# Joining the q and k projections of a transformer block into one matmul of 256 columns

**Profile.** One profiled execution on the slowest core, in us unless ns is written; L12 is line 12 of the kernel. 1 busy time (PEld: TensorE's weight loads), 2 busy tenths in 40 slices (PEclk: granted clock), 3 DMA queues, 4 the chain that ended last, 5 costly groups with the idle time before them and its releaser, 6 DMA issues.

```text
span 213.1 us, 4626 instructions
## 1 busy us (share of the span) xinstructions
PE 188.3 (88%) x1476; PEld 169.1 (79%) x1476; DVE 175.8 (82%) x546; ACT 132.8 (62%) x256; POOL 113.6 (53%) x145
## 2 busy tenths in 40 slices
PE   0285987998999999999999999999999999999751
PEld 0184975988988989897989788979898999898650
DVE  4988889997889898999899989987778866467894
ACT  2034677776577868776978687866777673564301
POOL 5177644691496639338943794386566643001241
PEclk9999999999999999999999999999999999999998
DMA  3523311001100200021002100210021003000111
GB/s 105 88 98 104 96 34 22 0 5 28 25 3 0 49 3 0 0 54 49 0 0 49 49 0 0 48 50 5 0 49 52 0 2 98 3 0 3 49 49 49
DMA packets 5184, 7.02 MB, mean 33 GB/s; under 512 B 944, under 2 KB 2224, under 8 KB 5168
## 3 DMA queue, kind: packets, MB, share of 16 engines
q1 hardware_dynamic: 5168, 6.82, 12.1%
HBM read 2.62 MB, written 2.10 MB: 22 GB/s over the span
## 4 chain that ended last, share of the span: by engine, by line
PE 56%; DVE 25%; issue 8%; ACT 3%; DMA 3%; SPq 2%; POOL 2%; DVEq 1%; ACTq 0%; POOLq 0%
PE ST L985 10%; PE M L992 8%; PE OB L985 7%; PE SM L940 6%; PE ST L972 5%; PE ST L973 5%; DVE f_amax L758 3%; DMA X<-in_L_attn_x 3%; DVE f_xs L771 2%; DVE f_y L805 2%; PE M L1056 2%; DVE f_scale L760 2%; PE SM L1014 2%; DVE f_stats L686 2%; PE M L1110 2%
## 5 line engine op out<-in xcount | busy, mean ns | idle before, releaser
L663 DVE TENSOR_REDUCE q_lo<-SM 128x1 fp32r<-128x512 f32 x64 | 42.7, 686 | 10.0 <-PE SM L940 9.6
L456 ACT ACTIVATE PT<-ST 128x512 f32<-128x512 f32 x64 | 34.7, 594 | 12.7 <-PE ST L973 12.6
L372 POOL TENSOR_TENSOR f_rstd<-f_var,half_pow 128x4 f32<-128x4 f32 x16 | 16.5, 1033 | 38.3 <-DVE f_var L694 38.3
L985 PE MATMUL ST<-V,PT 128*128 128x66 f32 (+1 forms) x256 | 32.2, 275 | 0.5 <-ACT PT L456 0.5
L985 PEld LDWEIGHTS OB<-V,PT 128*128 128x128 f32 x256 | 31.2, 192 | 1.8 <-issue 0.6
L985 PE MATMUL OB<-V,PT 128*128 128x66 f32 (+1 forms) x256 | 32.4, 274 | 0.0
L985 PEld LDWEIGHTS ST<-V,PT 128*128 128x128 f32 x256 | 30.9, 191 | 1.0 <-ACT PT L456 0.6
L940 PE MATMUL SM<-AK,AQ 128*128 128x512 f32 x64 | 28.9, 459 | 1.0 <-DVE q_lo L663 0.9
L992 PE MATMUL M<-w_qkv,xnT 128*128 128x128 f32 x192 | 27.9, 282 | 0.7 <-ACT xnT L497 0.7
L972 PE MATMUL ST<-AQ,AK 128*128 128x512 f32 x64 | 27.6, 432 | 0.0
L992 PEld LDWEIGHTS M<-w_qkv,xnT 128*128 128x128 f32 x192 | 24.4, 191 | 1.5 <-ACT xnT L497 1.1
(11 more groups left out here) (134 smaller groups left out, 397.1 us busy)
## 6 DMA issues: line engine op xcount, KB each, us to landing
X<-in_L_attn_x SPq DMA_DIRECT2D x8, 256.0 KB, 2.6
BK<-AK SPq DMA_DIRECT2D x16, 128.0 KB, 2.2
out<-X SPq DMA_DIRECT2D x7, 256.0 KB, 2.0
out<-X SPq DMA_DIRECT2D x2, 128.0 KB, 1.8
rhs_sb<-in_L_ffn_rhs SPq DMA_DIRECT2D x1, 64.0 KB, 2.4
w_qkv<-in_L_attn_Wq SPq DMA_DIRECT2D x1, 64.0 KB, 2.1
w_qkv<-in_L_attn_Wk SPq DMA_DIRECT2D x1, 64.0 KB, 2.1
w_qkv<-in_L_attn_Wv SPq DMA_DIRECT2D x1, 64.0 KB, 1.9
```

What stands on the lines that cost most here:

```text
L372: g.tensor_tensor(rstd[:, n0:n1], var[:, n0:n1], half_pow[:, n0:n1], ALU.pow).then_inc(rstd_ok, 1)
L456: a.activation(PT[h][:, kt, :], ST[kt % 2][:, :], ACT.Exp, scale=SCALE).then_inc(exp_ok[h], 1)
L663: v.tensor_reduce(q_lo[:, h, qt, HD:HD + 1], SM[qt % 2][:, :], AX.X, ALU.max, negate=True).then_inc(max_ok[h], 1)
L985: last = t_.matmul(OB[h][:, qt * VW:(qt + 1) * VW], PT[h][:, kt, qt * P:(qt + 1) * P], V[:, bass.ds(b * NT + kt, 1), h, :].rearrange("p t ...
```

**Old kernel.**

| | before |
|---|---|
| time, median of 3 runs | 216.55 us (216.05 to 217.23) |
| profiled execution, span | 213.1 us |
| TensorE matmul busy | 188.3 us (88%), 1476 instructions |
| VectorE busy | 175.8 us (82%), 546 instructions |
| ScalarE busy | 132.8 us (62%) |
| GpSimd busy | 113.6 us (53%) |
| chain that ended last | PE 56%, DVE 25%, issue 8%, ACT 3%, DMA 3% |

**Task.**

```python
def attn(x):                                   # x: [8, 512, 128]
    q = (x @ Wq + bq).reshape(B, T, H, HD).transpose(0, 2, 1, 3)
    k = (x @ Wk + bk).reshape(B, T, H, HD).transpose(0, 2, 1, 3)
    v = (x @ Wv + bv).reshape(B, T, H, HD).transpose(0, 2, 1, 3)
    q_spatial, k_spatial = nrope(q[..., 32:]), nrope(k[..., 32:])   # rotary, upper half of a head
    q, k = concat(q[..., :32], q_spatial), concat(k[..., :32], k_spatial)
    attn = softmax(q @ k.T / sqrt(64))
    return (attn @ v).transpose(0, 2, 1, 3).reshape(B, T, E) @ Wo + bo

def ffn(x):
    s, r = absmax(x, rows) / 127, absmax(rhs, columns) / 127
    return (round(x / s) @ round(rhs / r)) * s * r

x = x + 0.5 * ffn(layernorm(x))
x = x + attn(layernorm(x))
x = x + 0.5 * ffn(layernorm(x))
```

**Change tried.** Each token tile now has one matmul with the weights of q and k side by side, 256 columns. Bank M0 takes q and k of token tiles 0 and 1, bank M1 those of tiles 2 and 3. A bias addition covers one bank, so two tiles of both q and k, and writes them to the same places of qk as before. The rotation of q, and that of k, waits for both additions. The places of the two groups of matmuls and of the two additions in the engines' programs stay.

```diff
@@ -168,8 +168,8 @@
         a_xn_ok = sem("a_xn_ok")
         a_xnTp = sem("a_xnTp"); xnT_ok = sem("xnT_ok")
 
-        x1c_ok = sem("x1c_ok"); q_ps = sem("q_ps"); k_ps = sem("k_ps"); v_ps = sem("v_ps")
-        q_ok = sem("q_ok"); k_ok = sem("k_ok"); v_ok = sem("v_ok")
+        x1c_ok = sem("x1c_ok"); qk_ps = [sem(f"qk_ps{j}") for j in range(2)]; v_ps = sem("v_ps")
+        qk_ok = [sem(f"qk_ok{j}") for j in range(2)]; v_ok = sem("v_ok")
         rope_m = [sem("rope_mq"), sem("rope_mk")]; rope_ok = [sem("rope_q"), sem("rope_k")]
         qhi_ok = sem("qhi_ok"); qlo_ok = sem("qlo_ok"); khi_ok = sem("khi_ok"); klo_ok = sem("klo_ok")
         aq_ps = [sem(f"aq_ps{h}") for h in range(H)]; ak_ps = [sem(f"ak_ps{h}") for h in range(H)]
@@ -313,7 +313,8 @@
             v2 = v.rearrange("p n (s c) -> p n s c", s=2)
             sin_v = sin2[:, :, :, :, :].rearrange("p t h s c -> p (t h) s c")
 
-            eng.wait_ge((q_ok, k_ok)[i], cnt("B", s))
+            eng.wait_ge(qk_ok[0], cnt("B", s))
+            eng.wait_ge(qk_ok[1], cnt("B", s))
             if isinstance(s, int) and s == -1:
                 eng.wait_ge(k_pool, 13)
             g.tensor_tensor(rope_c[:, i], v, cos2[:, :, :, :, :].rearrange("p t h s c -> p (t h) (s c)"), ALU.mult).then_inc(m_ok, 1)
@@ -740,14 +741,15 @@
             def shift_e(s):
                 shift(f_shift, f_mv, f_rstd, NT, fe_rstd_ok, fe_shift_ok, f_xn_e, cnt("D", s))
 
-            def add_bias(s, i):
-
-                dve.wait_ge((q_ps, k_ps)[i], cnt("B", s))
-                after(dve, (True, (qlo_ok, klo_ok)[i], prev("B", s)))
+            def add_bias(s, j):
+
+                dve.wait_ge(qk_ps[j], cnt("B", s))
+                after(dve, (True, qlo_ok, prev("B", s)))
+                after(dve, (True, klo_ok, prev("B", s)))
                 if isinstance(s, int) and s == -1:
                     dve.wait_ge(ld_w3, 16 * 8)
-                v.tensor_tensor(qk[:, i, :, :], (M0, M1)[i][:, :].rearrange("p (t e) -> p t e", t=NT),
-                                b_qk[:, i, :].unsqueeze(1).broadcast_to([P, NT, E]), ALU.add).then_inc((q_ok, k_ok)[i], 1)
+                v.tensor_tensor(qk[:, :, 2 * j:2 * j + 2, :], (M0, M1)[j][:, :].rearrange("p (t i e) -> p i t e", t=2, i=2),
+                                b_qk[:, :, :].unsqueeze(2).broadcast_to([P, 2, 2, E]), ALU.add).then_inc(qk_ok[j], 1)
 
             def row_scales(s):
 
@@ -948,7 +950,7 @@
                     after(pe, (runs("D", s), oT_ok, cnt("D", s)), (isinstance(s, int) and s == 0, f_y_a, 2),
                           (runs("A", s - 1), f_y_a, prev("A", s)))
                 else:
-                    after(pe, (runs("B", s), q_ok, cnt("B", s)), (True, v_ok, cnt("C", s)))
+                    after(pe, (runs("B", s), qk_ok[0], cnt("B", s)), (True, v_ok, cnt("C", s)))
                 for qt in range(NT):
                     last = t_.transpose((M2, M0)[h][0:HD + 1, qt * P:(qt + 1) * P].bitcast(F32R), q_lo[:, h, qt, :], ident_r[:, :])
                 last.then_inc(bq_ps[h], 1)
@@ -987,11 +989,12 @@
                 if qt == NT - 1:
                     last.then_inc(pv_ps[h], 1)
 
-            def project(i, bank, ok, tiles=range(NT)):
-                for t in tiles:
-                    last = t_.matmul(bank[:, t * E:(t + 1) * E], xnT[:, t * P:(t + 1) * P], w_qkv[:, i, :], start=True, stop=True)
-                if tiles[-1] == NT - 1:
-                    last.then_inc(ok, 1)
+            def project_qk_tiles(j):
+
+                for t in range(2):
+                    last = t_.matmul((M0, M1)[j][:, t * 2 * E:(t + 1) * 2 * E], xnT[:, (2 * j + t) * P:(2 * j + t + 1) * P],
+                                     w_qkv[:, 0:2, :].rearrange("p i e -> p (i e)"), start=True, stop=True)
+                last.then_inc(qk_ps[j], 1)
 
             def q_operand(s, h):
 
@@ -1030,20 +1033,23 @@
                     last = t_.transpose(M1[:, t * P:(t + 1) * P], a_xn[:, t, :], ident[:, :])
                 last.then_inc(a_xnTp, 1)
 
-            def project_q(s):
+            def project_first(s):
 
                 pe.wait_ge(xnT_ok, cnt("B", s))
                 if isinstance(s, int) and s == -1:
                     pe.wait_ge(ld_w3, 16 * 8)
                     pe.wait_ge(k_dve, K_C_OUT)
                 after(pe, (True, v_ok, prev("B", s)))
-                project(0, M0, q_ps)
+                project_qk_tiles(0)
 
             def project_v(s, tiles):
 
                 if tiles[0] == 0:
-                    after(pe, (runs("C", s), bq_ok[1], cnt("C", s)), (True, q_ok, cnt("B", s)))
-                project(2, M0, v_ps, tiles)
+                    after(pe, (runs("C", s), bq_ok[1], cnt("C", s)), (True, qk_ok[0], cnt("B", s)))
+                for t in tiles:
+                    last = t_.matmul(M0[:, t * E:(t + 1) * E], xnT[:, t * P:(t + 1) * P], w_qkv[:, 2, :], start=True, stop=True)
+                if tiles[-1] == NT - 1:
+                    last.then_inc(v_ps, 1)
 
             def project_o(s, tiles):
 
@@ -1116,11 +1122,11 @@
                 if last_scores:
                     keep_clock(4, M1)
                 if B:
-                    project_q(s)
+                    project_first(s)
                 if C:
                     q_low(s, 0)
                 if B:
-                    project(1, M1, k_ps)
+                    project_qk_tiles(1)
                 if C:
                     score_for_max(s, 1, 0)
                     if last_scores:
@@ -1192,10 +1198,10 @@
             score_for_max(0, 1, 1)
             transpose_xn(0)
             scores(0, 0, (0, 1))
-            project_q(0)
+            project_first(0)
             ffn_transpose(-1)
             scores(0, 0, (2, 3))
-            project(1, M1, k_ps)
+            project_qk_tiles(1)
             score_for_max(0, 1, 2)
             ffn_product_a(-1)
             values(0, 0, 0)
```

More of the change, by code:

```diff
@@ L1066, in ffn_transpose @@
                 pe.wait_ge(f_q_ok, rounds(s))
-                after(pe, (runs("B", s) and ffn_bank(s) is M1, k_ok, cnt("B", s)), (runs("E", s - 1), f_y_e, prev("E", s)))
+                after(pe, (runs("B", s) and ffn_bank(s) is M1, qk_ok[1], cnt("B", s)), (runs("E", s - 1), f_y_e, prev("E", s)))
                 for t in range(lo, hi):
@@ L1173, in _ @@
             transpose_xn(-1)
-            project_q(-1)
+            project_first(-1)
             ffn_transpose(-2)
-            project(1, M1, k_ps)
+            project_qk_tiles(1)
             ffn_product_a(-2)
```

**Effect.** The kernel now needs 2.7% more time.

The changed kernel takes 222.48 us (median of four, 221.66 to 223.37) against 216.89 us of the kernel before: ratio 1.0272, 95% interval 1.0233 to 1.031, so 5.6 us slower. The prediction had the direction right and the time outside its range, 1.3 us above the upper end. One execution of a later run, the kernel before with more dummy matmuls, was in a slow state (222.77 us at a mean clock of 0.856) and stays out of its ratio.

The account below looks back on a forecast made before the run. It took TensorE and a VectorE-GpSimd relay as the steady limit, with late hand-overs paid in full in the first 50 us; 216.55 + 1.8 + 1.2 + 0.2 = 219.75, predicted 219.6 us, range 216.8 to 221.2.

Parts of the forecast that it names:

- Joining saves TensorE nothing: TensorE's q and k projections: eight passes of 256 columns take as long as sixteen of 128, so nothing is saved.
- The rival: TensorE's projections: a pass costs its weight load, saving 7.1 us over eight sequences, 212.6 us; faster by over 0.5%: 0.12.
- passes over 66 columns: TensorE passes just as long as 128-column ones, put down to the weight load underneath; called the forecast's weakest point.
- The rotation moves by 2.2 us in step -1: GpSimd's first rotation of q, ahead of the loop, waits for both additions: from 22.91 to 25.08 us.
- 1.8 us of loss in step -1: First rotation of q ahead of the loop: starts 2.2 us later, of which 1.8 us counts as lost.
- 1.2 in step 0: Second rotation of q ahead of the loop: starts 1.4 us later (39.91 to 41.32), 1.2 us counted as lost.
- 0.2 in the loop: Four full-loop steps: a power operation keeps GpSimd until about the additions' end; under 0.1 us each, 0.2 in all.
- absorbed as forecast: Last two projecting steps: GpSimd waits for rounded q anyway, so 0.65 us of later rotation costs nothing.
- the sum stopped at the waits: Whole kernel: 216.55 us plus waits of 1.8, 1.2 and 0.2 us gives 219.75 us.

**Why the prediction was right in its direction and wrong in its size.**

The main cause is that q's rotation on GpSimd has to wait for both bias additions in the two steps ahead of the loop. The kernel before with nothing but this wait added took 221.37 us, 1.0287 times its time; the change itself cost 1.0272. The joined matmuls are innocent: with them in steps 1 to 6 only, and the two early steps as before, the ratio was 1.001 (0.9978 to 1.0042). In what follows, dummy matmuls are matmuls whose result nothing uses, added so that TensorE stays at work.

- **Joining saves TensorE nothing: right.** Four passes of 256 columns took 0.86 us where eight of 128 took 0.89 us. The rival, that a pass costs its weight load and the change would gain up to 7.1 us, is out. That passes over 66 columns are as long as those over 128 says only that something other than the columns bounds the short ones; no run shows what. The Trainium skill, page "FP8 and Floating Point Precision", section "TensorE Precision Notes", counts four passes through the array for true FP32; the trace agrees, with two instructions for each matmul at two clocks per column (0.86 us / 4 = 0.215 us for 256 columns at 2.4 GHz is 516 clocks).
- **The rotation moves by 2.2 us in step -1: right.** With the clock held up by dummy matmuls on both sides it began at 25.02 us instead of 22.84 us.
- **1.8 us of loss in step -1, 1.2 in step 0, 0.2 in the loop, 3.2 in all: borne out as a sum of the waits near the full clock.** The changed kernel with three groups of extra dummy matmuls took 218.81 us, 1.0145 times the kernel before (1.0078 to 1.0212), which is 3.1 us; the fastest executions of the two, both near the full clock (0.994 and 0.996), are 3.3 us apart. Against the kernel before with the first of these groups, 215.35 us, it is 3.5 us. From step 1 to the end the profiled executions lost 0.2 us. In the last two projecting steps the rotation waited 1.4 us longer, and GpSimd's idle time ahead of q's low part was as much shorter (1.66 to 0.30 us), so that wait was absorbed as forecast.
- **How the sum falls on steps -1 and 0: less sure.** With the wait in step -1 alone and two groups of dummies the kernel before took 217.42 us: 1.6 us (1.0 to 2.1) above its time without dummies, 2.1 us above its time with the first group, and 2.5 us in the trace. Of these 2.5 us, 0.35 are a rotation that takes 2.70 us instead of 2.35, as it now runs beside VectorE's; the prediction did not have that. What is left for step 0 is 218.81 - 217.42 = 1.4 us by time, while the trace lets TensorE's old idle time of 0.97 us ahead of the FFN transposes take up most of it; that is not settled.
- **The step that failed: the sum stopped at the waits and priced everything else at the speed of before.** It had no term for TensorE's clock. The hand-overs ahead of the loop leave TensorE idle while it waits for q, 1.81 us in the changed kernel at 29.67 to 31.48 us where it had been 0.19 us, in a stretch that had gaps already. Its granted clock then fell to half around 40 to 44 us. Scores, transposes and the start of the first projection of step 0 ran at half speed there, 3.47 us for work that had taken 1.89 us, and the lag behind the kernel before grew from 5.07 to 6.64 us. The same fall stands in the kernel with the wait alone (0.56 at 38 to 41 us), while the two traces of the kernel before, with and without a first group of dummies, have the full clock there. Two groups of dummy matmuls in the gaps brought the changed kernel from 1.0272 to 1.0204, and a third brought it to 1.0145; the first group alone did nothing measurable for the kernel before (0.9984, 0.9955 to 1.0014). So of the 5.6 us some 3.1 to 3.5 are the wait and the other 2.1 to 2.5 go with the clock, an estimate from these times. The changed kernel's four executions had a mean clock of 0.961 to 0.972, and those of the kernel with the wait alone 0.964 to 0.980; 32 executions of the kernel before, made beside the experiments, had 0.975 to 0.996. The Trainium skill, page "TensorE: Matmul & The Clock Gate", Part 1, "What's actually happening", says that the gate is set by how busy the engine has recently been; the rows agree as far as they go, 1.00 before the gaps and 0.50 behind them.
- **What stays open.** Which gap causes which fall was not isolated. With two gaps partly filled the clock fell behind the next, at 49 us; with three it still fell at 38 us in the profiled execution; with the wait in step -1 alone and the first two groups of dummies it did not fall there. A fall at 20 to 27 us also came in the kernel with joined matmuls in steps 1 to 6 only, which changes nothing ahead of the loop. It left that execution 1.9 us behind at step 1, so part of the clock's cost varies from execution to execution in both kernels.

**What to carry to other kernels.**

When two producers are joined so that each half of the work holds some of both, every consumer of one of them now waits for the last half; count that wait where the pipeline is not yet full. Here the first step's wait was paid whole in the trace (2.5 us), while the steady loop hid it (0.2 us over all its steps). Look at the granted clock of the stretch before pricing a delay there: here a hand-over that came 2 us later also left the matrix engine idle, and a later stretch of some 4 us ran at half speed. Joining the fp32 matmuls along the moving columns saved nothing at 128 columns (0.86 us for 0.89 us), where the passes already cost their columns.

**What the runs showed of the hardware that was not expected.**

GpSimd and VectorE can slow each other when their elementwise operations run side by side. In the kernel before, GpSimd's rotation of q in step -1 ran mostly ahead of VectorE's of k: the first operation took 0.73 us, and VectorE's two sine products 0.48 us. After the change both rotations begin within 0.1 us of each other. The sine products before and after:

```profile
25.47 0.48 DVE L321 TENSOR_TENSOR rope_s<-qk,sin 128x128 f32<-128x128 f32 x2
```

```profile
27.88 1.28 DVE L322 TENSOR_TENSOR rope_s<-qk,sin 128x128 f32<-128x128 f32 x2
```

The sine products take 1.28 us, and GpSimd's first operation 0.96 us. That adds 0.4 us to GpSimd's rotation of q (2.36 to 2.76 us). The Trainium skill, page "GPSIMD Engine Reference", section "Specifications", says that GpSimd's SBUF interfaces are shared with VectorE, with contention for VectorE instructions of two SBUF inputs; these products have two and the trace agrees for them, but VectorE's first operation, with two as well, kept its 0.43 us (0.44 before).

Step 0 of the changed kernel has such a pair too. GpSimd's subtraction for the low part of q takes 1.79 us, where it took 1.28 us before, and VectorE's rounding into f_q beside it takes 1.38 us, where it took 0.43 us with GpSimd idle:

```profile
52.74 1.79 POOL L334 TENSOR_TENSOR q_lo<-qk,q_hi 128x512 fp32r<-128x512 f32 x1
```

```profile
53.44 1.38 DVE L778 TENSOR_SCALAR f_q<-f_xs 128x512 bf16<-128x512 f32 x1
```
